# First two score tiles and the output weights' splits laid among the last four groups of k, the output weights held in eight pieces

**Profiler page.** The page is one execution under the profiler, slowest core; times in us unless marked ns, Lnnn a source line. Parts: engine busy times, 40 slices in busy tenths (PEclk is TensorE's granted clock), DMA queues, the critical chain, the costliest instruction groups (busy, mean ns, idle before and its releaser), DMA issues.

```text
span 1522.2 us, 26128 instructions; the slowest of 8 cores (1510.9 to 1522.2 us)
## 1 busy us (share of the span) xinstructions
PE 1459.5 (96%) x10636; PEld 987.7 (65%) x10636; DVE 724.7 (48%) x1041; ACT 339.5 (22%) x450; POOL 91.9 (6%) x174
## 2 busy tenths in 40 slices
PE   4899999979999999999999999999899999999995
PEld 2454444436666767788844888844788845888742
DVE  6874223324444333366632556622556613675613
ACT  3663011121111111122210223201223211232300
POOL 0121000000000000000002100002000002000001
PEclk9788899999999999999999999999999999999998
DMA  7644567654476675955587755589655579644443
GB/s 210 209 152 140 121 148 162 162 117 113 130 198 157 150 192 157 281 158 153 152 249 225 231 151 149 151 249 242 202 150 153 156 244 267 203 149 150 151 140 105
DMA packets 85176, 265.55 MB, mean 174 GB/s; under 512 B 9537, under 2 KB 17985, under 8 KB 81730
## 3 DMA queue, kind: packets, MB, share of 16 engines
q1 hardware_dynamic: 69282, 190.48, 42.1%
q0 software_dynamic: 15776, 73.41, 19.1%
HBM read 218.24 MB, written 64.49 MB: 186 GB/s over the span
## 4 chain that ended last, share of the span: by engine, by line
PE 86%; DMA 6%; DVE 3%; issue 2%; ACT 1%; POOL 1%; DVEq 0%; POOLq 0%; SPq 0%; ACTq 0%
PE ps L226 84%; DMA sx<-x 6%; PE ps L342 1%; PE ps L660 1%; DVE fh L220 1%; DVE d_s L220 1%; DMA xt<-x 0%; POOL out L89 0%; POOL sx L89 0%; DVE d_g L220 0%; DVE s_fp L220 0%; DVE st L302 0%; DVE wo_lo L223 0%; DVE st L303 0%; ACT xnsc L330 0%
## 5 line engine op out<-in xcount | busy, mean ns | idle before, releaser
L226 PE MATMUL ps<-xs,ring 128*128 128x256 f16 x5376 | 590.0, 273 | 8.5 <-DVE d_s L220 6.4
L226 PEld LDWEIGHTS ps<-xs,ring 128*128 128x128 f16 x5376 | 526.4, 98 | 72.4 <-issue 10.0
L226 PE MATMUL ps<-ring,hA_hi 128*128 128x512 f16 x672 | 254.7, 379 | 0.0
L226 PE MATMUL ps<-ring,hA_lo 128*128 128x512 f16 x672 | 254.7, 379 | 0.0
L226 PEld LDWEIGHTS ps<-ring,hA_lo 128*128 128x128 f16 x672 | 65.8, 98 | 78.9
L226 PEld LDWEIGHTS ps<-ring,hA_hi 128*128 128x128 f16 x672 | 65.8, 98 | 78.8
L226 PE MATMUL ps<-xnT_hi,wqh 128*128 128x512 f16 x256 | 100.6, 393 | 0.0
L226 PE MATMUL ps<-xnT_lo,wqh 128*128 128x512 f16 x256 | 100.6, 393 | 0.0
L226 PE MATMUL ps<-xnT_hi,wql 128*128 128x512 f16 x256 | 100.5, 393 | 0.0
L226 PE MATMUL ps<-pT_hi,v_hi 128*128 128x128 f16 x544 | 92.4, 220 | 6.1 <-DVE invr L726 6.1
L220 DVE TENSOR_TENSOR hA_lo<-fh,hA_hi 128x1536 f16<-128x1536 f32 (+1 forms) x48 | 95.1, 2016 | 1.8 <-ACT hA_hi L215 1.8
(11 more groups left out here) (119 smaller groups left out, 1500.2 us busy)
## 6 DMA issues: line engine op xcount, KB each, us to landing
ring<-wst_scr SPq DMA_DIRECT2D x252, 512.0 KB, 4.1
pb<-wprep POOLq DMA_DIRECT2D x18, 1024.0 KB, 10.4
wst_scr<-tb SPq DMA_DIRECT2D x72, 256.0 KB, 5.1
xs<-xs_scr POOLq DMA_DIRECT2D x8, 1792.0 KB, 17.6
wst_scr<-pb SPq DMA_DIRECT2D x54, 256.0 KB, 3.1
xt<-x SPq DMA_DIRECT2D x16, 512.0 KB, 6.5
xs_scr<-s_sp POOLq DMA_DIRECT2D x16, 512.0 KB, 5.2
sscr<-stl SPq DMA_DIRECT2D x16, 512.0 KB, 2.7
```

What stands on the lines that cost most here:

```text
L226: return k.op("te", lambda e: e.matmul(out, lhsT, rhs, start=start, stop=stop, skip_group_check=shared), inc=inc)
```

**Starting point.**

| what | value |
|---|---|
| the profiled execution's own time | 1523.7 us |
| its span on the slowest core (core 6) | 1522.2 us |
| spans of the eight cores | 1510.9 to 1522.2 us |
| granted TensorE clock, mean of a core | 0.966 to 0.972 |
| timed executions | 1742.38, 1524.05, 1738.79 us |
| TensorE matmul busy | 1459.5 us (96% of the span) |
| VectorE, ScalarE busy | 724.7 us (48%), 339.5 us (22%) |

**Computes.**

```python
# x: (8, 2048, 1024) fp32, one sequence of 2048 tokens for each core
xn = (x - mean) / sqrt(var + eps)                     # layernorm, no affine
q, k, v = split(xn @ w_qkv.T, 3)                      # 512 wide each, one head
attn = softmax(causal(q @ k.T / sqrt(512)))           # 2048 x 2048, lower triangle
s = (attn @ v) @ w_out.T + b_out                      # 512 -> 1024
h = silu(xn @ w_gate.T / 127) * (xn @ w_up.T / 127)   # hidden 3072, int32 weights
g = silu(h @ w_down.T / 127)
out = x + s * g
```

**Change tried.** Five things are moved; the arithmetic stays.

1. The scores of query tile 0, their mask and softmax are listed after group 29 (`mi` 7, `n` 1) and the scores and mask of tile 1 after group 30, so two groups of k, then one, stand behind them on TensorE. The scores wait for the block of k they read (`kq_ok`) and not for the end of all q and k work.
2. The output weights are eight tiles of one chunk each, in place of two tiles of four chunks. Chunk 0 lies on the even weight tile's fp32 buffer, chunk 1 on the odd one's, chunk 2 on the FP16 parts of the even tile, chunk 3 on those of the odd one. So chunks 0, 1 and 2 are split after groups 28, 29 and 30, and only chunk 3 after group 31.
3. The load of the output weights is listed after `mi` 6.
4. The early units 3 to 6 follow groups 13, 16, 20 and 23 in place of 14, 18, 22 and 25.
5. The first PSUM uses of attention wait for the bank they take and not for all evacuations of q and k, and ScalarE's copy of the first transposed probabilities waits for the split of chunk 1 and not of chunk 3.

```diff
-    wo = (place("wo_hi", [128, KQ, D], FP16, at=at(R3 + 16)),
-          place("wo_lo", [128, KQ, D], FP16, at=at(R3 + 24)))
+    wo = [[place(f"wo_{n}{hw}", [128, D], FP16, at=at(R3 + o)) for hw, o in enumerate(os)]
+          for n, os in (("hi", (16, 20, 24, 26)), ("lo", (18, 22, 28, 30)))]
...
-    early_at = {2: 0, 6: 1, 10: 2, 14: 3, 18: 4, 22: 5, 25: 6}
+    early_at = {2: 0, 6: 1, 10: 2, 13: 3, 16: 4, 20: 5, 23: 6}
...
+    def wo_split(hw):
+        k.wait("se", t_wo, wsplit[6], wsplit[7], wuse[6], wuse[7] if hw == 3 else None)
+        t = copy("se", wo[0][hw], wof[hw], scale=SD)
+        k.wait("ve", t)
+        wo_lo[hw] = stt(wo[1][hw], wof[hw], SD, wo[0][hw], ALU.mult, ALU.subtract)
...
             t = evac_hi(b, t, dst, q_room)
             k.wait("ve", *q_room)
-            evac_lo(b, t, dst)
+            t = evac_lo(b, t, dst)
+            if mi == 7:
+                kq_ok[n] = t
+                if n == 0:
+                    early_sent = (st_tok[NEARLY - 1], st_tok[NEARLY - 2])
+                    sc_free.update({x: bank_free[x] for x in range(4)})
+                    wo_split(0)
+                elif n == 1:
+                    scores(0)
+                    sc_mask(0)
+                    softmax(0)
+                    wo_split(1)
+                elif n == 2:
+                    scores(1)
+                    sc_mask(1)
+                    wo_split(2)
             if grp in early_at:
                 prep_unit(early_at[grp])
             grp += 1
         wuse[mi] = k.tok("pe")
         if mi + 2 < 8:
             wq_load(mi + 2)
+        if mi == 6:
+            k.wait("sy", st_tok[NEARLY - 1], st_tok[NEARLY - 2], ve_unit[NEARLY - 1])
+            for hw in range(KQ):
+                t_wo = k.dma("sy", wof[hw], wo_r[:, hw], "dWo")
     pe_qkv = k.tok("pe")
+    tr_free.update({4: bank_free[4], 5: bank_free[5]})
+    av_free = bank_free[6]
+    out_free = bank_free[7]
+    wo_split(3)
...
-    scores(0)
-    sc_mask(0)
-    softmax(0)
-
-    wo_lo = [None] * KQ
-    for hw in range(KQ):
-        k.wait("se", t_wo, wsplit[7], wuse[7])
-        t2 = copy("se", wo[0][:, hw], wof[hw], scale=SD)
-        k.wait("ve", t_wo, t2)
-        wo_lo[hw] = stt(wo[1][:, hw], wof[hw], SD, wo[0][:, hw], ALU.mult, ALU.subtract)
...
         if i == 0:
-            k.wait("se", wo_lo[KQ - 1])
+            k.wait("se", wo_lo[1])
...
     for i in range(NT):
-        if i + 1 < NT:
+        if 1 < i + 1 < NT:
             scores(i + 1)
             sc_mask(i + 1)
```

More of the change, by code:

```diff
@@ L575, in build_program @@
     oa_ok = [None] * NT
[L576 to L579, removed]
+    kq_ok = [None] * 4
+    wo_lo = [None] * KQ
+    sc_free = {}
+    tr_free = {}
+    av_free = None
+    out_free = None
     stl_sent = [None, None]
@@ L591, in scores @@
             lo = sc_base(i) + b * 512
-            k.wait("te", *sc_free[lo // 512])
+            k.wait("te", kq_ok[i // 4], *sc_free[lo // 512])
             terms = []
@@ L622, in softmax @@
             sc_free[sc_base(i) // 512 + b] = (se_exp[i],)
-    scores(0)
-    sc_mask(0)
-    softmax(0)
-    wo_lo = [None] * KQ
-    for hw in range(KQ):
-        k.wait("se", t_wo, wsplit[7], wuse[7])
-        t2 = copy("se", wo[0][:, hw], wof[hw], scale=SD)
-        k.wait("ve", t_wo, t2)
-        wo_lo[hw] = stt(wo[1][:, hw], wof[hw], SD, wo[0][:, hw], ALU.mult, ALU.subtract)
+    prep_load(0)
+    prep_load(1)
+    k.wait("te", t_ones, t_rows, ps_free[1])
+    for n in range(2):
+        t_b = mm(psB[:, n * 512:(n + 1) * 512], ones1, brow[:, n * 512:(n + 1) * 512], True, True, inc=(n == 1))
@@ new lines, in build_program @@
+    k.wait("se", t_b)
+    se_bbc = copy("se", b_bc, psB)
+    bank_free[4] = bank_free[5] = (se_bbc,)
+    bank_free[6] = bank_free[7] = (ps_free[0],)
+    all_ok = (xn_ok[NP - 1], xn_ok[NT - 1])
+    q_room = (s_tok["slo"], spill[NP - 2], spill[NP - 1], ln_used[NP - 1, 1])
+    wo_r = woutT_d.ap().rearrange("(c p) o -> p c o", p=128)
+    def wo_split(hw):
[3 more added lines that the diff above has]
+        wo_lo[hw] = stt(wo[1][hw], wof[hw], SD, wo[0][hw], ALU.mult, ALU.subtract)
@@ new lines, in build_program @@
+    grp = 0
+    for mi in range(8):
+        if 1 <= mi < 7:
+            w_split(mi + 1)
+        for n in range(4):
+            b = grp % 8
+            k.wait("te", wsplit[mi], *all_ok, *bank_free.get(b, ()))
+            terms = []
+            for kc in range(KD):
+                terms += three([wqh[:, mi % 2, kc], wql[:, mi % 2, kc]],
+                               [xnT[0][:, 4 * n:4 * n + 4, kc], xnT[1][:, 4 * n:4 * n + 4, kc]])
+            t = mm_group(bank(b), terms)
+            cols = slice(n * 512, (n + 1) * 512)
+            dst = [x[:, mi % 4, cols] for x in (qT if mi < 4 else kT)]
+            t = evac_hi(b, t, dst, q_room)
+            k.wait("ve", *q_room)
+            t = evac_lo(b, t, dst)
[14 more added lines that the diff above has]
+                    wo_split(2)
+            if grp in early_at:
+                prep_unit(early_at[grp])
+            grp += 1
+        wuse[mi] = k.tok("pe")
+        if mi + 2 < 8:
+            wq_load(mi + 2)
+        if mi == 6:
+            k.wait("sy", st_tok[NEARLY - 1], st_tok[NEARLY - 2], ve_unit[NEARLY - 1])
+            for hw in range(KQ):
+                t_wo = k.dma("sy", wof[hw], wo_r[:, hw], "dWo")
@@ L635, in build_program @@
+    pe_qkv = k.tok("pe")
+    tr_free.update({4: bank_free[4], 5: bank_free[5]})
+    av_free = bank_free[6]
+    out_free = bank_free[7]
+    wo_split(3)
+    k.wait("gp", k.tok("dZ0"), k.tok("dZ1"), pe_qkv)
+    prep_load(NEARLY)
+    prep_load(NEARLY + 1)
     ring_tok = [None] * (NTB * NGRP)
@@ L700, in project @@
         for kc in range(KQ):
-            terms += three([oa[0][:, kc], oa[1][:, kc]], [wo[0][:, kc, cols], wo[1][:, kc, cols]])
+            terms += three([oa[0][:, kc], oa[1][:, kc]], [wo[0][kc][:, cols], wo[1][kc][:, cols]])
         t = mm_group(bank(7), terms)
```

**After the run.** Change in run time: -0.47%.

The changed kernel takes 1514.4 us against 1520.9 us (medians of 19 executions each); the ratio is 0.9953, with a 95% interval of 0.9944 to 0.9962. The medians lie 6.5 us apart; the ratio makes it 7.1 us of 1520.9 us, and 5.8 to 8.5 us by its interval. The profiled execution is core 1 with a span of 1512.9 us, the other cores 1507.2 to 1512.5 us; the page of before was core 6 with 1522.2 us.

A forecast was written before the change was run, and what follows sets the result against it. TensorE was taken to bound the kernel except for 9.7 us idle at one seam; about 6 us less idle time and about 2 us from score matmuls at full pace made 8 us off 1524, likeliest 1516 us, range 1510 to 1522.

The forecast's parts named there:

- the two short waits: After the last group of k: TensorE's 1.8 us waits for k's last evacuation and tile 0's exponential; both go.
- the long one: TensorE's 6.1 us wait for tile 0's probabilities behind four output-weight splits; three of the splits move among the groups of k.
- The wait that is left: Behind the last group of k: its evacuation, one split and the copy of transposed probabilities, one gap of 3.5 us.
- The idle time saved: TensorE's idle time in the seam after the last group of k, 9.7 us before: about 6 us go.
- the scores of tile 1 still have to run: Score matmuls of tile 1, about 1.3 us, ran inside the old wait's chain and still have to run.
- the clock: Score matmuls of tile 2, at half pace after the long gap, should not be so after a short one: about 2 us more.
- The danger that was named: Last k weights' load, slowed by stores and output-weight load, makes TensorE wait some 10 us at group 28: 1526 us; slower: 0.01.

**Why the prediction was right, and which term was off.**

The forecast was 1516 us, within 2%, and the kernel took 1514.4 us against 1520.9 us, by the ratio 7.1 us less (5.8 to 8.5). **The cause of the gain is idle time of TensorE at the one place where it had to stop, between the last group of k and the first product with v.** It fell from 9.7 us in three waits (1.8, 1.8 and 6.1) to one wait of 3.2 us, and the time between two fixed points around that place fell from 37.4 to 30.4 us on the profiled cores. With scores and splits put back to their old place, and the shifted units, the earlier load and the eight pieces kept, the kernel took 1.001 times the time before (0.9993 to 1.0028). So by the interval at most 0.07%, about 1 us, was gained elsewhere. That 1516 us lies so near is in part luck: the forecast took 8 us off 1524 us, one execution that lay 3 us above the median of before, and it took the saving about 1 us too large; the two errors partly cancel.

*Both moved parts matter.* The forecast had the two short waits go with the scores and the long one with the splits. Moving the splits alone shortened the seam by 4.5 us, moving the scores alone by 3.4 us, both together by 7.2 us (medians of eight cores): less than the sum. The likely reason is that the exponential and the splits stand behind one another on ScalarE (before, the splits start at 330.79 us, right after the exponential), so that moving either also shortens the wait for the other; this is argued, not tested. With the scores alone moved the kernel as a whole did not gain: it took 1.014 and 1.016 times the time before, because behind the seam a pair of cores or more ran at a granted clock of 0.81; why is open.

*The wait that is left was forecast as 3.5 us and is 3.2 us*, and the timeline shows in it what was named: the evacuation of the last group, one split of 1.05 us on ScalarE and 1.23 us on VectorE, and the transposed probabilities. The idle time saved, forecast as about 6 us, is 6.5 us. The remark of the forecast that the scores of tile 1 still have to run has no part in this: they were never idle time, cost TensorE the same in either place, and 9.7 - 3.5 = 6.2 us holds without them.

*The term that failed is the clock.* Around this place the granted clock of TensorE moves between two levels, 1.00 (2.4 GHz) and 0.50 (1.2 GHz). The forecast added 2 us because the scores of tile 2, which ran at half pace behind the old wait of 6.1 us, should run at full pace behind a short one. They did not: behind the wait of 3.2 us the granted clock is 0.50 from 330.4 to 333.4 us, and from the first product with v to the first projection matmul it takes 4.5 us, as against 4.6 us before (medians of eight cores 4.5 and 4.8). The step gave 0.1 to 0.3 us, not 2 us. The idea was right and the wait not short enough: with the last split left out the wait was 1.7 us, the clock stayed at 1.00, and the seam became 3.1 us shorter for 1.5 us less waiting. With the scores alone put back there were two waits, of 2.5 and 2.4 us with only a transpose of 0.3 us between them, and the scores behind them ran at half pace again. The Trainium skill describes this in "TensorE: Matmul & The Clock Gate", section "HAM oscillation — how this bites in real kernels": a pause between bursts of matmuls, if it is long enough, makes the next burst start at the lower clock. The trace agrees in kind, but the drop came here behind a pause of 3.2 us and behind the two of 2.5 and 2.4 us, which are shorter than that section names; there was none behind 1.7 us.

The sum: 6.5 us of waits, 0.1 us of clock and about 0.4 us that no wait accounts for make the 7.0 us of the seam. Of the 0.4 us, 0.3 us is probably the transpose of tile 0, which stood alone between two waits before (331.03 us, 0.30 us) and now follows the last group without a wait; the rest is probably the running out of the matmuls ahead of a wait that went, which the trace counts as busy. Both are argued, not tested.

*The danger that was named did not come:* that the load of the last k weights, now issued behind stores, would be slowed and keep TensorE waiting some 10 us. The split of these weights was forecast to end near 301 us and to be needed at about 304 us. It ended at 299.3 us, and TensorE did not stop; from issue to the start of the split it took 6.2 us, before 6.8 us.

**What to carry to other kernels.**

Where one engine is busy without gaps on both sides of a seam, the waits in that seam were worth about their length at the end of the kernel here (6.5 us of waits, 7.1 us of time), and they go when preparation that depends on an early part of a stage is listed inside the stage instead of behind it. To list it there, its memory has to come free in pieces as well: splitting one buffer by the time at which its parts become free was what let three of four splits move. Count the clock behind a wait as part of the price of that wait, but book its return only from a row that shows full clock behind a wait of that length.

**What the runs showed of the hardware.**

A wait of TensorE of 3.2 us was followed by about 3 us at a granted clock of 0.50, two of 2.5 and 2.4 us with a transpose between them by about 5 us at 0.50 to 0.51 (334.4 to 339.7 us), one of 1.7 us by none. During the wait of 3.2 us itself the record shows 1.00; on the profiled core the matmuls slowed 0.4 us after work had resumed.

A third level of the granted clock, 0.81, stands in every profile. All eight cores of all seven profiled executions ran at 0.81 or 0.82 from 50 to 200 us, with TensorE busy throughout. In the two profiled executions of the kernel with early scores and late splits, three pairs of neighbouring cores (4 and 5; 2 and 3; 6 and 7) had a second such stretch, 0.81 from 345 to 500 us, which took their spans from about 1510 to about 1540 us, while the other pair of the same die stayed at 1.00. In each of the nine executions of that kernel at least one pair had a mean clock of 0.952 or less. The kernel with scores put back had such a pair in two of ten executions (1549.7 and 1539.6 us). Two listings with the same work can thus differ in how often cores are held at a lower clock; the cause stays open.

The other way round, six of the nineteen executions of the changed kernel had a pair at a mean clock of 0.988 to 0.991, whose cores took 1478 to 1490 us. No profile of such a pair was kept. That it went without the early stretch is a guess: 150 us at 0.81 in place of 1.00 make about 28 us by estimate.
